# Attention scores head by head in the four quadrants of the array, one score step per attention, and another order of all engines

## The diff under test

1. K holds no zeros: `X.K` is 64 columns for a sequence, with the keys in rows 0 to 63 and again in rows 64 to 127. A score matmul takes the 64 rows of one head, the 64 columns of one sequence and 64 moving columns, so four of them lie in the four quadrants of the array. 32 matmuls of 64x64x64 take the place of 16 of 128x64x128 in an attention.
2. One step `S` takes the place of `S0` and `S1` on PE. It waits for both banks, for the keys and for both halves of the queries. The two banks now hold the even and the odd heads (swapped for the second sequence), and DVE's two steps read them so.
3. `ORDER` and `TURNS` are new for every engine.
4. The two clears of K in DVE's setup are gone (L1504, L1505).

```diff
-        c.PT0@4 c.PT1@4 b.m0@3 c.O@4 b.m1@3 a.S0@1 c.eb@5 b.xt@2 c.W@4 b.x@2 b.yT@3 c.ct@4 b.z@2 c.lg@4
...
+        a.PT0@2 a.PT1@2 b.gt@3 c.S@4 c.qs@4 b.E0@3 b.E2@3 c.qt@4 a.O@2 a.kv@1 a.q0@1 b.E1@3 b.E3@3 c.oT@5
...
-            X.K = sb(f"{s}_K", [P, BT, P])
+            X.K = sb(f"{s}_K", [P, BT, S])
...
-                def scores(half):
-                    def run(t):
-                        pe.wait_ge(*banks.free(f"{s}.S{half}", t))
-                        if half == 0:
-                            pe.wait_ge(*dve.at("K1", t))
-                        pe.wait_ge(*act.at(f"q{half}", t))
-                        for m in range(4):
-                            for b in range(BT):
-                                mm = pe.matmul(bank(f"S{half}")[b * S:(b + 1) * S, m * P:(m + 1) * P],
-                                               X.qT[:, 4 * half + m, b * S:(b + 1) * S], X.K[:, b, :],
+                def scores(t):
+                    pe.wait_ge(*banks.free(f"{s}.S0", t))
+                    pe.wait_ge(*banks.free(f"{s}.S1", t))
+                    pe.wait_ge(*dve.at("K1", t))
+                    pe.wait_ge(*act.at("q1", t))
+                    for hp in range(HP):
+                        for b in range(BT):
+                            for half in range(2):
+                                rows, side = slice(half * DH, (half + 1) * DH), half if b == 0 else 1 - half
+                                mm = pe.matmul(bank(f"S{side}")[b * S:(b + 1) * S, hp * S:(hp + 1) * S],
+                                               X.qT[rows, hp, b * S:(b + 1) * S], X.K[rows, b, :],
                                                start=True, stop=True)
...
-                        dst = X.K[part, :, :].rearrange("p b (q j) -> p (b q) j", j=S)[:, half:4 - half:3 - 2 * half, :]
+                        dst = X.K[part, :, :]
...
-                        heads = slice(8 * half, 8 * half + 8)
-                        dve.wait_ge(*p.at(f"S{half}", t))
+                        heads = slice(half, H, 2)
+                        dve.wait_ge(*p.at("S", t))
...
-                dve.memset(A.K[:, :, :], 0.0)
-                dve.memset(C.K[:, :, :], 0.0)
```

More of the change, by code:

```diff
@@ L108 @@
     "pe": """
-        c.PT0@4 c.PT1@4 b.m0@3 c.O@4 b.m1@3 a.S0@1 c.eb@5 b.xt@2 c.W@4 b.x@2 b.yT@3 c.ct@4 b.z@2 c.lg@4
-        c.ex0@4 b.out@3 a.q1@1 b.xiT@2 c.xt@3 a.S1@1 c.kv@3 c.q0@3 c.q1@3 c.kT@3 b.a0@2 b.a1@2 c.S0@3 c.qs@3
-        b.gt@2 a.xt@0 c.qt@3 c.S1@3 a.PT0@1 a.PT1@1 c.ex1@4 b.E0@2 a.O@1 b.E1@2 b.E2@2 c.ex2@4 c.oT@4 a.kv@0
-        a.W@1 b.E3@2 c.ex3@4 b.G@2 a.q0@0""",
+        a.PT0@2 a.PT1@2 b.gt@3 c.S@4 c.qs@4 b.E0@3 b.E2@3 c.qt@4 a.O@2 a.kv@1 a.q0@1 b.E1@3 b.E3@3 c.oT@5
+        c.ex2@5 a.W@2 a.q1@1 c.ex3@5 b.G@3 a.S@1 c.PT0@4 c.PT1@4 b.m0@3 b.xt@2 c.O@4 b.m1@3 c.eb@5 b.x@2
@@ L113 @@
+        c.W@4 b.z@2 a.xt@0 c.ct@4 b.yT@3 b.xiT@2 c.lg@4 c.ex0@4 b.out@3 b.a0@2 b.a1@2 c.xt@3 c.ex1@4 c.kv@3
+        c.q0@3 c.q1@3 c.kT@3""",
     "act": """
[L114 to L117, removed]
+        c.O0@5 c.O1@5 b.xe@3 b.xs@3 c.rstd2@5 c.cT@5 b.ze@3 b.yT@4 a.xnT@1 b.xiT@3 a.expm@2 c.le@5 a.prob@2
@@ L118 @@
+        b.zs@3 a.rstd@0 c.rstd@4 b.ae0@3 b.ae1@3 c.xnT@4 b.nl@3 c.ksq@4 c.kr@4 c.q0@4 c.q1@4 a.PT0@2 a.PT1@2
+        b.BT@3 c.qr@4 b.E0@3 a.O0@2 a.O1@2 b.E1@3 b.E2@3 c.expm@4 b.E3@3 c.prob@4 a.rstd2@2 c.oT@5 a.q0@1
+        a.q1@1 b.rms@2 c.PT0@4 c.PT1@4 b.xnT@2""",
     "dve": """
-        c.qs@4 b.nh@3 c.S0@4 c.S1@4 c.ac2@5 a.st@0 c.ac3@5 c.mx@4 c.sub@4 c.ac4@5 a.K@1 c.den@4 a.V@1
-        a.st2@2 b.Gm@3 a.mk@1 c.ac5@5 a.c@2 b.t0@3 b.t1@3 b.xn@2 c.ac6@5 b.t2@3 c.ac7@5 c.out@5 b.t3@3
-        b.yl@2 a.S0@1 c.st2@4 c.c@4 b.xg@2 c.cl@4 c.lg@4 a.xn@0 c.oh@4 c.ac0@4 b.xi@2 c.ac1@4 b.x1@3 c.st@3
@@ L122 @@
-        b.zg@2 c.xn@3 a.S1@1 c.mk@3 b.zi@2 c.ks@3 b.xl@2 a.mx@1 a.sub@1 c.K@3 c.V@3 a.den@1 b.ag@2 b.BC@2""",
+        b.xi@3 c.c@5 c.cl@5 b.zg@3 a.sub@2 c.lg@5 b.xl@3 a.st@0 c.oh@5 c.ac0@5 b.x1@4 c.st@4 c.xn@4 a.den@2
+        b.ag@3 b.zi@3 a.xn@0 c.ac1@5 c.ac2@5 b.BC@3 c.ks@4 b.nh@3 a.mk@1 c.V@4 c.mk@4 c.ac3@5 c.K@4 c.qs@4
+        c.S0@4 c.S1@4 a.K@1 a.V@1 c.mx@4 c.sub@4 c.ac4@5 a.st2@2 c.den@4 c.ac5@5 c.ac6@5 a.c@2 c.ac7@5
+        b.Gm@3 b.xn@2 a.S0@1 a.S1@1 b.t1@3 b.yl@2 b.t0@3 b.t3@3 b.t2@3 c.out@5 b.xg@2 a.mx@1 c.st2@4""",
@@ L123 @@
     "pool": """
-        b.u2@3 b.u3@3 b.y0@3 b.y1@3 b.y2@3 b.y3@3 b.y@3 b.dx@2 a.addm@1 b.resid@2 c.qsq@3 a.norm@1 c.addb@3
-        c.addm@3 b.u1@2 b.u0@2 c.norm@3""",
+        b.y@3 a.norm@1 c.qsq@3 b.resid@2 b.dx@2 c.addb@3 c.addm@3 b.u0@2 b.u2@2 b.u1@2 c.norm@3 b.u3@2
+        a.addm@0 b.y0@2 b.y1@2 b.y2@2 b.y3@2""",
     "sp": """
-        a.mask@1 a.x@0 b.xres@3 c.store@5 c.mask@2""",
+        a.mask@1 b.xres@3 a.x@0 c.mask@3 c.store@5""",
 }
@@ L142 @@
     0: """
[L143 to L144 removed]
+        a.PT0@2>act.PT0 a.O0@2>act.O01 a.W@2>dve.cn c.O1@4>act.O11 b.xiT@2>dve.xl c.xt@3>act.xnT
+        c.q0@3>act.q0""",
     1: """
[L146 removed]
+        a.PT1@2>act.PT1 c.qs@4>dve.qs a.kv@1>dve.V c.ex2@5>dve.ac5 a.S0@1>dve.S0 b.m1x@3>dve.t3
+        a.xt@0>act.xnT b.a0@2>dve.Bt""",
     2: """
[L148 removed]
+        a.O1@2>act.O11 a.q1@1>act.q1 c.PT1@4>act.PT1 c.O0@4>act.O01 c.lg@4>dve.lb b.a1@2>dve.Ct""",
     3: """
[L150 removed]
+        c.S1@4>dve.S1 a.q0@1>act.q0 c.PT0@4>act.PT0 b.xt@2>dve.yl b.x@2>dve.xi b.yT@3>act.yT""",
     4: """
[L152 removed]
+        b.E2@3>act.E30 a.S1@1>dve.S1 c.eb@5>dve.out b.out@3>dve.x1 c.ex1@4>dve.ac3 c.kT@3>dve.K1""",
     5: """
[L154 removed]
+        c.S0@4>dve.S0 c.oT@5>act.oT b.m1s@3>dve.t2 b.z@2>dve.zi c.q1@3>act.q1""",
     6: """
[L156 to L157 removed]
+        b.E0@3>act.E10 b.E3@3>act.E31 b.G@3>dve.Gm b.m0x@3>dve.t1 c.W@4>dve.cn c.ct@4>dve.cl c.ex0@4>dve.ac1""",
     7: """
[L159 removed]
+        b.gt@3>act.CD3 c.qt@4>act.qr_l b.E1@3>act.E11 c.ex3@5>dve.ac7 b.m0s@3>dve.t0 c.kv@3>dve.V""",
 }
```

9 lines of the change are left out of this document (4 added, 5 removed).

## The computation

```python
# first attention (the second one normalises q and k, its bias comes from positions)
q = (xn @ Wq).reshape(b, n, H, DH).transpose(0, 2, 1, 3) * scale      # H = 16, DH = 64
k, v = split(xn @ Wkv)                                                # one head for all 16
k, v = concat(null_k, k), concat(null_v, v)
sim = einsum('bhid,bjd->bhij', q, k) + bias                           # the score step
sim = where(causal_mask | ~mask, neg, sim)
attn = softmax(sim, axis=-1)
out = einsum('bhij,bjd->bhid', attn, v).reshape(b, n, INNER) @ Wo
out = layernorm(out, g_out)
```

## Where the time went without the edit

| | us |
|---|---|
| median of 3 runs | 1672.65 (1672.32 to 1687.18) |
| profiled execution | 1675.37 |
| its span in the trace | 1673.5 |
| PE busy | 1533.2 (92%) in 11855 matmul instructions |
| weight loads (PEld) busy | 1210.5 (72%) |
| DVE, ACT, POOL busy | 1136.4 (68%), 1032.8 (62%), 879.4 (53%) |

### Profiler output for the unedited kernel

One profiled execution on the slowest core, in us unless ns is written; L12 is line 12 of the kernel. 1 busy time (PEld: TensorE's weight loads), 2 busy tenths in 40 slices (PEclk: granted clock), 3 DMA queues, 4 the chain that ended last, 5 costly groups with the idle time before them and its releaser, 6 DMA issues.

```text
span 1673.5 us, 33588 instructions
## 1 busy us (share of the span) xinstructions
PE 1533.2 (92%) x11855; PEld 1210.5 (72%) x11855; DVE 1136.4 (68%) x2624; ACT 1032.8 (62%) x2431; POOL 879.4 (53%) x552
## 2 busy tenths in 40 slices
...
DMA packets 40362, 27.98 MB, mean 17 GB/s; under 512 B 19826, under 2 KB 38402, under 8 KB 40196
## 3 DMA queue, kind: packets, MB, share of 16 engines
...
## 4 chain that ended last, share of the span: by engine, by line
PE 76%; DVE 6%; ACT 6%; issue 5%; POOL 2%; POOLq 0%; DVEq 0%; SPq 0%; DMA 0%; ACTq 0%
PE bank L680 14%; PE bank L744 13%; PE bank L708 8%; PE bank L634 7%; PE bank L636 7%; PE bank L635 7%; PE bank L845 3%; DVE u L1406 2%; PE bank L721 2%; PE bank L664 2%; ACT c_qT L1000 2%; PE bank L813 2%; PE bank L648 1%; PE bank L838 1%; PE bank L659 1%
## 5 line engine op out<-in xcount | busy, mean ns | idle before, releaser
L1698 POOL TENSOR_TENSOR y<-y,u 128x512 f32<-128x512 f32 x128 | 165.8, 1295 | 56.7 <-DVE u L1406 35.4
L1690 POOL TENSOR_TENSOR u<-xe,Ef 128x512 f32<-128x512 f32 x96 | 127.9, 1346 | 95.8 <-ACT Ef L1116 95.8
L1683 POOL TENSOR_TENSOR y<-xe,d_row 128x512 f32<-128x512 f32 x32 | 41.0, 1281 | 238.4 <-DVE xe L1353 186.1
L1116 ACT ACTIVATE Ef<-bank 64x512 f32<-64x512 f32 x256 | 151.0, 590 | 4.7
L1659 POOL TENSOR_TENSOR a_prob<-a_prob,a_mask 128x1024 f32<-128x1024 f32 x32 | 75.6, 2362 | 124.6 <-DVE a_prob L1274 124.6
L680 PEld LDWEIGHTS bank<-a_xnT,a_wq 128*128 128x128 f32 x1024 | 123.9, 194 | 15.4 <-ACT Ef L1116 13.3
L680 PE MATMUL bank<-a_xnT,a_wq 128*128 128x128 f32 x1024 | 130.1, 281 | 1.7 <-ACT Ef L1116 1.7
L1650 POOL TENSOR_TENSOR c_prob<-c_prob,c_bias 128x1024 f32<-128x1024 f32 x32 | 75.9, 2371 | 102.0 <-DVE c_prob L1278 102.0
L934 ACT ACTIVATE c_rstd_l<-c_mv,eps 128x1 f32<-128x1 f32 x64 | 18.9, 295 | 177.0 <-DVE c_mv L1212 177.0
L744 PE MATMUL bank<-c_wo,c_prob 128*128 128x256 f32 x512 | 120.3, 389 | 5.1 <-ACT c_prob L1010 5.0
L680 PE MATMUL bank<-c_xnT,c_wq 128*128 128x128 f32 x1024 | 122.8, 278 | 0.0
...
## 6 DMA issues: line engine op xcount, KB each, us to landing
...
```

The costliest lines, as they stand in the source:

```text
L1116: act.activation(Ef[l][seq, :], src, ACT.Exp, scale=-1.0).then_inc(a.done(f"E{l}{b}"), 1)
L1690: pool.tensor_tensor(u[l][:, :], xi[:, :], (E0u if l == 0 else Ef[l])[:, :], ALU.mult)\
L1698: pool.tensor_tensor(y[:, :], y[:, :], tm[l][:, :], ALU.add).then_inc(g.done(f"y{l}"), 1)
```

## Timing with the edit

Change in run time: -1.1%.

The changed kernel takes **1659.61 us** (median of 4 runs, 1656.79 to 1662.17) beside 1674.59 us for the kernel before (4 runs, 1672.32 to 1687.18), a ratio of 0.9885, 95% interval 0.984 to 0.9929. Repeated in another session it takes 1655.55 us (6 runs, 1654.13 to 1659.27), ratio **0.9881 (0.9857 to 0.9906)**. It is faster by 1.2%, inside the forecast's range; the forecast of 1644 was 12 to 16 us too low. Both intervals exclude no change, and both reach across the 1% at which the prediction had drawn its line for faster. Executions of the kernel before spread from 1669 to 1691 us, its median from 1674.6 to 1685.5 between sessions, the longer ones mostly at a lower mean granted clock (0.96 beside 0.97); why is open. Ratios from different sessions are therefore not compared with each other.

What follows compares the result with a forecast made beforehand. TensorE (PE) was taken to set the pace: 1675.4 - 29 x 0.9 a tile - 1 for head and tail = 1648, 2.7 less as a median 1645, stated as 1644 us; own range 1626 to 1662, overall 1608 to 1682.

Steps and rivals of the forecast that it cites:

- The score step: Scores on PE: two quadrant steps of 1.10 us replace four of 1.02 us, gaining 1.9 us a tile.
- Both rules of the Trainium skill: Score step: row tiles cannot share a PSUM bank simultaneously; starts about 25 ns apart at least, making a step 1.77 us.
- The tile: Steady-state distance of two b.xt: 44.5 us without waits plus 2.2 of waits, 46.7 instead of 47.58.
- c.PT0: PE step waiting for the whole softmax of c within the same iteration: new wait 0.5 us.
- c.ct: PE step waiting for c.c, with b.z and a.xt as cover: new wait 0.7 us.
- c.W: PE step waiting for ACT's c.O1, with m1, eb and b.x as cover: new wait 0.3 us.
- c.lg: PE step waiting for c.cl, with b.yT and b.xiT as cover: new wait 0.35 us.
- c.qs: PE step waiting for POOL's square of q: new wait 0.35 us.
- The two-deep rival: Score quadrants run two deep, a step costs 1.8 to 1.9 us, 0.65 us a tile lost, 1665 us; chance 18%.
- The slow rival: c's softmax chain to c.PT0 stays 21.9 us, PE waits 3.5, tile 49.35, total 1729 us; chance 10%.
- The head: Start to steady state: tile 0's b.xt 7 us later, next two tiles 10 us less, together -3 us.
- The tail: After the last b.xt: +2 us, c.kv of the last tile 66 us behind its b.xt, not 64.

Runs made afterwards that it cites:

- the order alone: Changed kernel's new order of all engines with the old score matmuls (16 of 128 columns, K with zeros): 1678.93 us, ratio 0.9984 to the kernel before.
- The first execution: First profiled execution of the changed kernel, nothing further changed: 1662.17 us.
- the waits filled: Changed kernel with identity transposes put into TensorE's waits of the last three tiles: 1649.97 us in one run.
- the shortened chain alone: Changed kernel with GpSimd adding the second attention's bias and mask together before the scores arrive, then to them in one pass: 1631.93 us, ratio 0.9701.
- all four edits: Changed kernel with bias folded before the third iteration, c.ac3 ahead of b.nh, bias and mask added together first, and filled waits: 1615.87 us, ratio 0.9637.

## Looking back

### Why the prediction was right in side and off in size

- **The score step** was given 1.10 us and takes 1.09. Taking the 512-column quadrant rows as the measure was right: 14.4 ns an instruction for 14 (15.0 from the first start to the last, over 63), and no loss from a shared bank. Both rules of the Trainium skill that the prediction weighs would have given a step of 1.8 to 1.9 us.
- **The tile**: 46.7 forecast, 46.7 measured, but this is luck in part: two errors cancel. The waits came to 1.6 us and not 2.2; the tile without waits to 46.7 - 1.6 = 45.1 and not 44.5. PE's busy time fell by 1.6 us a tile (46.7 to 45.1), not by the counted 1.9, though the score steps themselves gave the 1.9 between their starts; what took the rest back is open. Of the five listed waits c.PT0 (0.5 given, 0.51) was exact, c.ct half (0.7, 0.38), c.W and c.lg absent; c.qs was there but hidden by c.kT, which had "next to none" of room and no price.
- **The two-deep rival** (0.65 us a tile for a step of 1.9) was priced too low: the order alone costs 0.9 over the changed kernel.
- **The slow rival** had the right mechanism: the softmax chain of c does end at c.PT0. From the end of c.q1 (811.31 less c.kT's wait of 0.40) to c.PT0 (830.42) it takes 19.5 us, near the 19.2 of my count and not 21.9; 2.2 us of it are worth 0.6 us a tile.
- **The head** came 5 us sooner in the repeat (176.4 to 171.3), with -3 given, though with both its terms smaller than I had them (+2 and -7 for +7 and -10); POOL's bias fold in front of b.y, which I did not list, holds back 4 us. The first execution lost 7 to VectorE's late start.
- **The tail is the step that failed**: +2 given, +7 to +8 measured. The lag that I moved was priced about right: from b.xt of tile 31 to the next c.PT0 it takes 45.3 us and took 42.6. The rest is the last iteration, from c.PT0 to c.PT0, which I took at the length that it had: 45.9 us before (1598.91 to 1644.78), 51.7 now (1580.36 to 1632.04). The waits ahead of c.PT0 are not the cause, they are 12.8 us together in both kernels (3.42 and 9.40, 4.25 and 8.55). The difference lies ahead of c.kv: from c.PT0 to c.kv 27.1 us (1580.36 to 1607.46) in place of 21.8. There the granted clock is 0.75 in the mean and was 0.93, a cost that I put at nothing, and c.ex1 now stands ahead of c.kv, in series. With the waits filled the last iteration takes 46.9 us (1573.51 to 1620.45), 23.0 of them to c.kv (1596.55): so the clock is worth 4 to 5 of the 5.8 us. The one that is left I put down to c.ex1, untested. Filled waits alone take the tail from 124.3 to 119.7, the shortened chain alone to 119.6; with all four edits it is 111.9, more than the two gains added. Why is open.
